# A gated attention and quantised FFN block: probabilities split into f16 parts and transposed by DMA

## The diff under test

The normalised probabilities are no longer transposed in f32 by TensorE. They are scaled by 4096 and written as an f16 high part (ScalarE) and an f16 low part (VectorE for five units of eight, GpSimd for three); 16 DMA transposes of 128x1024 f16 for each batch entry put both into the layout that the product with V takes, and two more transpose xq, which TensorE did. V is split into f16 parts too, and that product becomes three f16 products instead of one in f32: 96 matmuls for each entry where there were 64. The three layernorm applications move from VectorE to ScalarE, the subtraction kv_lo moves to GpSimd. The two banks of the removed transpose become a second pair of score banks. K and Q are single-buffered. All engines get new orders, iteration t handles entries t to t-5, and there are 37 iterations where there were 36. All DMA transposes are issued from SyncE's queue, with the loads and stores. The diff, cut to its core:

```diff
+        k_h, k_l = sb("k_h", [P, DT, 2 * S], F16), sb("k_l", [P, DT, 2 * S], F16)
+        q_h, q_l = sb("q_h", [P, DT, S], F16), sb("q_l", [P, DT, S], F16)
+        v_h, v_l = sb("v_h", [P, 2, KT, D], F16), sb("v_l", [P, 2, KT, D], F16)
         probs = sb("probs", [P, 2, 2, 2 * S])
+        p_split = sb("p_split", [P, 2, 2, 2 * 2 * S], F16)
+        pT = sb("pT", [P, 2, 2, 2 * KT, S], F16)
...
         gen = pb("gen", [P, GEN, 512])
-        sim_ps = pb("sim_ps", [P, 2, 512])
-        pT_ps = pb("pT_ps", [P, 2, KT, P])
+        sim_ps = pb("sim_ps", [P, SIMS, 2, 512])
         pv_ps = pb("pv_ps", [P, 512])
 
...
@@ sync
+            def transpose_hi(b, s):
+                sp.wait_ge(sig.p_hi, UNITS * b + s + 1)
+                sp.sem_inc(sig.passed, 1)
+                if due(PAIRS * b + s // TT - 1):
+                    sp.wait_ge(sig.pv_psum, PAIRS * b + s // TT - 1)
+                    sp.sem_inc(sig.passed, 1)
+                qt = s % TT
+                sp.dma_start_transpose(pT[:, s // TT % 2, 0, :, qt * P:(qt + 1) * P], p_split[:, s % 2, 0, :]).then_inc(sig.pT_hi_landed[s % 2], 16)
...
@@ tensor
-            def transpose_probs(t, s, par):
-                lag, unit = finished_unit(t, s)
-                n = UNITS * (t - lag) + unit
-                pe.wait_ge(sig.p_normed, 2 * (n + 1))
-                if due(n):
-                    pe.wait_ge(sig.pT_ready, n)
-                for h in range(2):
-                    for kt in range(KT):
-                        mm = nc.tensor.transpose(pT_ps[:, h, kt, :], probs[:, unit % 2, h, kt * P:(kt + 1) * P], identf[:, :])
-                mm.then_inc(sig.pT_psum, 1)
-
...
+            def pv(b, pair, k):
+                if at(b, 0) and pair == 0:
+                    pe.wait_ge(sig.wmean_ready, 2)
+                pe.wait_ge(sig.v_lo, KT * (b + 1))
+                for landed in (sig.pT_hi_landed[0], sig.pT_hi_landed[1], sig.pT_lo_landed[0], sig.pT_lo_landed[1]):
+                    pe.wait_ge(landed, landings(b, TT * pair))
                 if due(PAIRS * b + pair):
                     pe.wait_ge(sig.oT_lo, PAIRS * b + pair)
                 for kt in range(KT):
-                    for h in range(2):
-                        c = (2 * pair + h) * DH
-                        mm = nc.tensor.matmul(pv_ps[DH * h:DH * h + DH, 0:S], v32[:, k, kt, c:c + DH], pT[:, h, kt, :],
-                                              start=(kt == 0), stop=(kt == KT - 1))
+                    for i, (vv, hl) in enumerate(((v_h, 0), (v_l, 0), (v_h, 1))):
+                        for h in range(2):
+                            c = (2 * pair + h) * DH
+                            mm = nc.tensor.matmul(pv_ps[DH * h:DH * h + DH, 0:S], vv[:, k, kt, c:c + DH], pT[:, pair % 2, hl, KT * h + kt, :],
...
@@ scalar
+                    act.wait_ge(*lo_made(b, s - 2))
                 for h in range(2):
-                    nc.scalar.activation(probs[:, s % 2, h, :], sim_ps[:, h, :], ACT.Exp, bias=nmax[:, s % 2, h:h + 1], scale=1.0,
+                    nc.scalar.activation(probs[:, s % 2, h, :], sim_ps[:, s % SIMS, h, :], ACT.Exp, bias=nmax[:, s % 2, h:h + 1], scale=1.0,
...
+            def sums_scale(b, s):
+                act.wait_ge(sig.exp_done, 2 * (UNITS * b + s + 1))
+                nc.scalar.activation(sums_sc[:, s % 2, :], psums[:, s % 2, :], ACT.Copy, scale=1.0 / P_SC).then_inc(sig.sums_scaled, 1)
+
+            def probs_hi(b, s):
+                act.wait_ge(sig.rinv_ready, UNITS * b + s + 1)
+                if due(UNITS * b + s - 1):
+                    act.wait_ge(sig.pT_hi_landed[s % 2], landings(b, s - 2))
+                for h in range(2):
+                    mm = nc.scalar.activation(p_split[:, s % 2, 0, h * 2 * S:(h + 1) * 2 * S], probs[:, s % 2, h, :], ACT.Copy, scale=rinv[:, s % 2, h:h + 1])
+                mm.then_inc(sig.p_hi, 1)
+
...
+            def probs_split(b, s):
                     nc.scalar.activation(probs[:, s % 2, h, :], probs[:, s % 2, h, :], ACT.Copy, scale=rinv[:, s % 2, h:h + 1]) \
+                nc.scalar.activation(p_split[:, s % 2, 0, :], probs[:, s % 2, :, :].rearrange("p h n -> p (h n)"), ACT.Copy).then_inc(sig.p_hi, 1)
...
+            def normalised(dst, src, rs, sh, done):
+
+                for tt in range(TT):
+                    nc.scalar.activation(dst[:, tt, :], src[:, tt, :], ACT.Identity, bias=sh[:, tt:tt + 1], scale=rs[:, tt:tt + 1]).then_inc(done, 1)
...
@@ vector
+            def probs_lo(b, s):
+                dve.wait_ge(sig.p_hi, UNITS * b + s + 1)
+                if due(UNITS * b + s - 1):
+                    dve.wait_ge(sig.pT_lo_landed[s % 2], landings(b, s - 2))
+                for h in range(2):
+                    part = slice(h * 2 * S, (h + 1) * 2 * S)
+                    lo = nc.vector.scalar_tensor_tensor(p_split[:, s % 2, 1, part], probs[:, s % 2, h, :], rinv[:, s % 2, h:h + 1],
+                                                        p_split[:, s % 2, 0, part], ALU.mult, ALU.subtract)
+                lo.then_inc(sig.p_lo, 1)
...
+            def v_lo_(b, j, k):
+                low(bank("v", j), v_l[:, k, j, :], v_h[:, k, j, :], 1.0 / W_SC, sig.v_hi, KT * b + j + 1, sig.v_lo)
...
@@ gpsimd
+            def kv_lo(b, j):
+                pool.wait_ge(sig.kvT_hi, 4 * b + j + 1)
+                part, tok = j % 2, slice(S * (j // 2), S * (j // 2) + S)
+                nc.gpsimd.tensor_tensor(kvT_l[:, 2 * part:2 * part + 2, tok], zT[:, j % 2, :, :], kvT_h[:, 2 * part:2 * part + 2, tok], ALU.subtract) \
+                    .then_inc(sig.kvT_lo, 1)
...
+            def probs_lo_pool(b, s):
+                pool.wait_ge(sig.p_hi, UNITS * b + s + 1)
+                if due(UNITS * b + s - 1):
+                    pool.wait_ge(sig.pT_lo_landed[s % 2], landings(b, s - 2))
+                nc.gpsimd.tensor_tensor(p_split[:, s % 2, 1, :], probs[:, s % 2, :, :].rearrange("p h n -> p (h n)"), p_split[:, s % 2, 0, :], ALU.subtract) \
+                    .then_inc(sig.p_lo_pool, 1)
```

More of the change, by code:

```diff
@@ L201, in build @@
             v_psum = sem("v_psum")
-            v_ready = sem("v_ready")
+            v_hi = sem("v_hi")
+            v_lo = sem("v_lo")
             sim_psum = sem("sim_psum")
@@ L298, in iterations @@
         def iterations(eng, iteration, weights=None):
-            for t in range(FIRST, LOOP0):
+            for t in range(0, LOOP0):
                 if weights:
@@ L335, in _, with constants @@
         def _(sp):
[L336 to L340, removed]
+            def constants():
                 with nc.allow_non_contiguous_dma(reason="small vectors, once"):
@@ L372, in iteration @@
-                if live(t, 3):
[L373 to L377, removed]
+                    transpose_hi(t - 2, 0)
+                if live(t, 0):
+                    load_ctx(t)
@@ new lines, in iteration @@
+                if live(t, 2):
+                    transpose_lo(t - 2, 0)
+                    transpose_hi(t - 2, 1)
+                    transpose_lo(t - 2, 1)
+                if live(t, 5):
+                    store(t - 5, 1, 1 - par)
+                if live(t, 0):
+                    load_x(t)
+                if at(t, 0):
+                    constants()
+                if live(t, 2):
+                    transpose_hi(t - 2, 2)
+                    transpose_lo(t - 2, 2)
+                    load_residual(t - 2)
+                    transpose_hi(t - 2, 3)
+                    transpose_lo(t - 2, 3)
+                    transpose_hi(t - 2, 4)
+                    transpose_lo(t - 2, 4)
@@ L404, in weights @@
                     pe.wait_ge(sig.const_ready, 1)
-                if t != 2:
+                if t != WEIGHTS:
                     return
-                pe.wait_ge(sig.k_lo, 2 * DT)
-                pe.wait_ge(sig.q_lo, 2 * 2)
-                pe.wait_ge(sig.v_ready, KT + KT // 2)
                 n = 0
+                for b in range(WEIGHTS):
+                    for use, part, lag, reader, per_row, count in USES:
+                        if lag is not None and b - lag >= 0:
+                            pe.wait_ge(reader, per_row * (b - lag) + count)
                 pe.wait_ge(sig.w_rounded, 2)
@@ new lines, in iteration @@
+                if live(t, 3):
+                    pv(t - 3, 3, 1 - par)
+                if live(t, 5):
+                    f2(t - 5, 1, 0)
+                    f2(t - 5, 1, 1)
+                    f2(t - 5, 1, 2)
+                if live(t, 1):
+                    xT(t - 1, 0)
+                if live(t, 2):
+                    v(t - 2, 3)
+                if live(t, 5):
+                    f2(t - 5, 1, 3)
+                if live(t, 2):
+                    sim(t - 2, 4)
+                    sim(t - 2, 5)
@@ new lines, in iteration @@
+                if live(t, 1):
+                    xT(t - 1, 1)
+                if live(t, 3):
+                    wo(t - 3, 0)
+                if live(t, 1):
+                    v(t - 1, 0)
+                if live(t, 3):
```

(339 more changed lines are left out.)

900 lines of the change are left out of this document (297 added, 603 removed).

## The program it belongs to

```python
# x, ctx: (32, 256, 512) f32; 8 heads of 64
xn = layernorm(ctx, gm, bm)
ln = layernorm(_layernorm(x), gl, bl)
q = (ln @ Wq) ; k, v = split(concat([xn, ln], -2) @ Wkv)     # 256 queries, 512 keys
attn = softmax(einsum('bhid,bhjd->bhij', q / scale, k))      # scale = 64 ** -0.5
x = x + tanh(g_xattn) * (einsum('bhij,bhjd->bhid', attn, v) @ Wout)
h = bit_linear(_layernorm(x), w1)       # int8 activations, ternary weights, 512 -> 2048
h = silu(depthwise_conv1d(h, conv_w, conv_b))                # 3 taps along the sequence
x = x + tanh(g_ffn) * bit_linear(h, w2)                      # 2048 -> 512
```

## Baseline

| | us |
|---|---|
| time, median of 3 runs | 2396.43 (2394.97 to 2396.79) |
| profiled execution, its own time | 2402.74 |
| span of its trace | 2400.9 |
| TensorE busy (matmul) | 2294.2 |
| VectorE busy | 1927.5 |
| ScalarE busy | 1644.1 |
| GpSimd busy | 892.1 |

### One profiled run, no edit

How to read it: one execution, slowest core, us unless ns; L and a number is a source line. 1 busy time by engine, 2 the same in 40 slices (tenths; PEclk the granted TensorE clock), 3 DMA queues, 4 the chain that set the end, 5 groups by cost and what they waited for, 6 DMA issues and landing times.

```text
span 2400.9 us, 45378 instructions
## 1 busy us (share of the span) xinstructions
PE 2294.2 (96%) x15176; PEld 1342.4 (56%) x15176; DVE 1927.5 (80%) x3469; ACT 1644.1 (68%) x2986; POOL 892.1 (37%) x847
## 2 busy tenths in 40 slices
PE   5799999999999999999999999999999999999865
PEld 2456555655555555555555556555555655555432
DVE  3567888888888888888887888888788878888787
ACT  5647767777766777776677777667767766776641
POOL 1402434323443432344443244444324444332344
PEclk9899999999999999999999999999999999999986
DMA  7010100011110001111001111000111100010000
GB/s 246 18 36 19 36 27 20 28 36 37 36 37 27 15 32 36 37 36 37 22 16 37 36 37 36 29 27 19 37 36 37 36 28 28 19 36 19 18 18 18
DMA packets 46331, 83.21 MB, mean 35 GB/s; under 512 B 9184, under 2 KB 9184, under 8 KB 45536
## 3 DMA queue, kind: packets, MB, share of 16 engines
q1 hardware_dynamic: 43440, 71.36, 8.9%
q10 hardware_dynamic: 2608, 8.39, 0.9%
HBM read 62.96 MB, written 16.78 MB: 33 GB/s over the span
## 4 chain that ended last, share of the span: by engine, by line
PE 88%; DVE 5%; ACT 3%; issue 2%; DMA 1%; SPq 0%; DVEq 0%; POOL 0%; ACTq 0%
PE gen L389 13%; PE gen L390 13%; PE gen L391 13%; PE pT_ps L454 10%; PE pv_ps L468 10%; PE gen L584 9%; PE gen L575 9%; PE sim_ps L442 8%; PE gen L480 2%; PE gen L559 1%; DVE late L1087 1%; DVE wT L949 1%; PE gen L543 1%; ACT probs L719 1%; DVE late L1080 0%
## 5 line engine op out<-in xcount | busy, mean ns | idle before, releaser
L1305 POOL TENSOR_SCALAR late<-late,cw,cb 128x256 f32<-128x256 f32 x512 | 449.8, 888 | 579.0 <-DVE late L1080 498.3
L1322 POOL TENSOR_TENSOR late<-late,sc 128x1024 f32<-128x1024 f32 x126 | 315.9, 2529 | 488.3 <-ACT sc L793 488.3
L719 ACT ACTIVATE probs<-sim_ps,nmax 128x512 f32<-128x512 f32 x512 | 346.5, 686 | 89.5 <-DVE nmax L992 89.1
L992 DVE TENSOR_REDUCE nmax<-sim_ps 128x2 f32<-128x1024 f32 x256 | 311.5, 1217 | 106.7 <-PE sim_ps L442 105.1
L725 ACT ACTIVATE probs<-probs,rinv 128x512 f32<-128x512 f32 x512 | 340.1, 716 | 17.8 <-DVE rinv L999 17.8
L735 ACT ACTIVATE pT<-pT_ps 128x1024 f32<-128x1024 f32 x256 | 260.8, 1019 | 104.3 <-PE pT_ps L454 99.9
L454 PE MATMUL pT_ps<-identf,probs 128*128 128x128 f32 x2048 | 276.6, 278 | 3.5 <-ACT probs L725 3.5
L575 PE MATMUL gen<-xqT,wT 128*128 128x256 bf16 x2048 | 269.8, 276 | 5.8 <-DVE late L1080 3.6
L454 PEld LDWEIGHTS pT_ps<-identf,probs 128*128 128x128 f32 x2048 | 226.7, 141 | 76.2 <-issue 51.0
L1087 DVE SCALAR_TENSOR_TENSOR late<-late,cw 128x256 f32<-128x256 f32 x512 | 233.0, 495 | 28.5 <-issue 28.2
L468 PE MATMUL pv_ps<-pT,v 128*64 128x256 f32 x2048 | 249.3, 385 | 0.0
(11 more groups left out here) (121 smaller groups left out, 4062.2 us busy)
## 6 DMA issues: line engine op xcount, KB each, us to landing
cin<-in_ctx SPq DMA_DIRECT2D x32, 512.0 KB, 3.4
xin<-in_x SPq DMA_DIRECT2D x32, 512.0 KB, 3.4
late<-in_x SPq DMA_DIRECT2D x32, 512.0 KB, 3.7
out<-late SPq DMA_DIRECT2D x64, 256.0 KB, 2.2
late<-in_L_ffn_w ACTq DMA_DIRECT2D x1, 4096.0 KB, 17.9
wT<-in_L_xattn_Wkv SPq DMA_DIRECT2D x1, 2048.0 KB, 13.1
late<-in_L_ffn_w ACTq DMA_DIRECT2D x1, 2048.0 KB, 8.6
wT<-in_L_ffn_w ACTq DMA_DIRECT2D x1, 2048.0 KB, 8.4
```

What stands on the lines that cost most here:

```text
L719: nc.scalar.activation(probs[:, s % 2, h, :], sim_ps[:, h, :], ACT.Exp, bias=nmax[:, s % 2, h:h + 1], scale=1.0, accum_out=psums[:, s % 2, ...
L1305: nc.gpsimd.tensor_scalar(y[:, c, :], u[:, j % 4, c % 2, 1:S + 1], cw[:, c, 1:2], cb[:, c:c + 1], ALU.mult, ALU.add) \
L1322: nc.gpsimd.tensor_tensor(silus(i), silus(i), rows(), ALU.mult) \
```

## On the chip

The edit cost 0.65% of the run time.

| | before | after |
|---|---|---|
| time, median, us | 2395.99 | 2410.7 (2409.63 to 2415.12) |
| profiled execution's span, us | 2400.9 | 2413.3 |
| TensorE busy, us | 2294.2 | 2030.9 |
| VectorE busy, us | 1927.5 | 2217.3 |
| ScalarE busy, us | 1644.1 | 1650.2 |

The ratio after to before is 1.0065, with a 95% interval of 1.0048 to 1.0083. The change makes the kernel slower by 0.65%, where 2210 us was forecast. TensorE lost 263 us of work and VectorE gained 290, so that the bound moved from one engine to the other. From one int16 cast to the same one eight entries later it is 566.57 us after and 562.28 us before, a period of 70.8 us where it was 70.3.

A forecast was written before the change was run, and what follows sets the result against it. TensorE bounded the loop before; after, TensorE and VectorE at about 61 us each plus waits give a period of 63.5 to 64 us. 32 x 64 + 162 = 2210 us, range 2135 to 2330 with 8 chances in 10.

The forecast's parts named there:

- TensorE bounds the loop before, and loses about 9 us an entry: Steady loop: TensorE busy 559.3 of 560 us; loses P transposes, 8.65 us an entry, and about 0.6 us for xq.
- The product of P and V in f16 parts: TensorE, product with V: 48 f16 pairs an entry at 0.16 us, 7.7 us, against 7.8 us in f32.
- VectorE's list grows to 60 or 61 us an entry: VectorE, steady loop: from 58.4 us a period, minus norms and kv_lo, plus 9.5 us of low parts, to 60 to 61.
- ten halves of probs_lo at about 0.68 us each: VectorE's low parts of P: with four v_lo, at about 0.68 us each, they add 9.5 us an entry.
- GpSimd, from 27 us, stays below 45 us: GpSimd, steady loop: its work per period grows from 27 us but stays below 45 us.
- 2.5 us as saved by moving that step: VectorE's context norm: giving it up was put at 2.5 us less a period.
- Period 63.5 to 64 us, 2210 us: Steady loop and whole kernel: two engines at 61 us plus waits give 63.5 to 64 us; 32 x 64 + 162 = 2210.
- The 2.5 to 3 us for waits: Steady loop: waits remain with two engines at 61 us, one order each and three gen banks, so 63.5 to 64 us.
- The time outside 32 periods: Outside the steady periods: 154 us before, plus some 8 for one more iteration, 162 us in the sum.
- The strongest way to a slower kernel is the DMA transposes: SyncE's one queue: transposes at twice 2.2 us, one by one, give a 75 us period, about 2560 us; slower overall: 0.10.

## Afterwards

### Why the prediction was wrong

The main cause of the result is that VectorE loses about 9 us an entry standing still beside GpSimd's operations. VectorE's busy time is 2217.3 us in the kernel after and 1933.6 us in the kernel whose GpSimd operations treat an eighth of their columns, with the same list of VectorE instructions: 283.7 us, or 8.9 us for each of 32 entries. The time differs by 300.8 us (2410.7 against 2109.94). Of the 283.7 us, the ten low-part operations on P that an entry has on VectorE (probs_lo) make 373.5 - 241.0 = 132.5 us, and the convolution taps 600.7 - 480.9 = 119.8 us. The period of 70.8 us is thus VectorE's list of 59.5, 8.8 of standing still and 2.5 in which it is not busy. The kernel with the short operations was 12% faster than the kernel before; it also leaves out most of GpSimd's work, so that the 17 us beyond VectorE's 283.7 can come from results that are ready earlier. With the loss the gain on TensorE is used up and the kernel is 0.65% slower.

- **TensorE bounds the loop before, and loses about 9 us an entry.** This held within about 1 us. Its busy time was 559.3 of 560 us, and it fell by 263 us in all, 8.2 us an entry. The product of P and V in f16 parts was put at 7.7 us an entry, 0.16 us a pair. Its 744 matmuls in 560 us are busy for 46.5 us, 0.125 us a pair and 6.0 us an entry, so that this term was 1.7 us too large. Where VectorE was not held up, TensorE came to 545.8 / 560 x 61.3 = 59.7 us of the 61 forecast.
- **VectorE's list grows to 60 or 61 us an entry.** This is the step that failed. The list itself was right, 543.35 / 560 x 61.3 = 59.5 us where GpSimd is short. The term that failed is its price beside this GpSimd: "ten halves of probs_lo at about 0.68 us each". The 0.68 us was the measured mean of an operation of the same shape that reads one operand from PSUM. With both operands in SBUF it takes 0.73 us alone and 1.21 us on average in the kernel after. The taps, whose instructions the change does not touch, were left at their old 0.50 us and rose to 0.65 and 0.60. Standing still beside GpSimd was no term of the sum; it measured 8.8 us a period.
- **GpSimd, from 27 us, stays below 45 us, with nothing more said of it.** The number was right (319.3 / 560 x 70.8 = 40.4 us). What was missing is what its operations do to VectorE. The trace before already showed a sign of it: an f32 layernorm step of VectorE had a mean of 1278 ns for one input and of 578 for the other.

```profile
L970 DVE TENSOR_SCALAR xin<-xin,xmv,xrs 128x512 f32<-128x512 f32 x8 | 4.3, 578 | 0.0
```

One slow pair of it ran while GpSimd scaled hidden rows, VectorE and then GpSimd in the kernel before:

```profile
1036.09 2.44 DVE L970 TENSOR_SCALAR cin<-cin,cmv,crs 128x512 f32<-128x512 f32 x2
```

```profile
1030.20 7.59 POOL L1322 TENSOR_TENSOR late<-late,sc 128x1024 f32<-128x1024 f32 x3
```

The prediction counted 2.5 us as saved by moving that step and did not ask why it was slow. VectorE then was not busy for 17% of the stretch and could take such stalls in; after the change it is not busy for 4%.

- **Period 63.5 to 64 us, 2210 us.** Wrong: 70.8 us. The 2.5 to 3 us for waits held: VectorE is not busy for 2.5 us of the period. The time outside 32 periods is 2410.7 - 32 x 70.8 = 145 us where 162 was forecast. With one-input GpSimd operations the period was 63.9 us and the time 2187.5 us, close to the forecast only by luck: VectorE was busy for 62.0 us of that period, some of it still standing still.
- **The strongest way to a slower kernel is the DMA transposes, if one lands in twice the 2.2 us of a plain transfer and they run one by one.** The kernel did get slower, but not for this. Those of P land in 3.2 us and not in 4.4, SyncE needs 1.2 us to issue one, and none of the long waits in the steady stretch is for them; the kernel with short GpSimd operations has all 18 of them in each entry and ran in 2109.94 us.

The behaviour itself is in the Trainium skill, page SBUF — State Buffer, section "Who interferes with whom": VectorE and GpSimd share one pair of SBUF ports, which one of them holds for a whole instruction while the other is blocked; on VectorE's side this concerns instructions with two SBUF inputs, beside a GpSimd instruction that reads SBUF, and some one-input forms, while reductions stay free. This case's traces agree: probs_lo of 0.73 us takes up to 2.89 us beside a scaling of 2.6 us, VectorE's one-input rounding of the hidden rows, put beside the scaling by a wait, up to 2.16 us where it took 0.68, the row maximum stays at 1.21 us, and the low part of K, with one operand in PSUM, at 0.68 us.

What stays open is the split between the kind of GpSimd's operation and its length. With the hidden scaling in two one-input passes of the old total length, the kernel took 2335 us, between 2255 us with one pass and 2411 us with the two-input form; the operations on P kept the mean that they had with one pass, 0.98 us, which speaks for the length of the single operation. Smaller gaps of the kernel after, 2.5 us of each period in which VectorE is not busy, were not looked into.

### What to carry to other kernels

Before work is moved to GpSimd because it is idle, or to VectorE because it has slack, list which VectorE operations have two SBUF operands, and price them beside GpSimd: in the worst case here, 2.89 us where 0.73 is the least, one waited out nearly a whole GpSimd operation of 2.6 us. One-input casts and conversions belong on the list too: the two that met the scaling here were slowed. A spread between the least and the mean duration of one group of equal shapes is the sign of it, and it does not show as a wait. If the two must run together, short GpSimd operations cost less, and so can one wait that moves the GpSimd operation away from them; here such a wait alone made the kernel 78 us faster, though VectorE's next operation, also held up, took part of the gain back. An operand in PSUM kept its duration here (0.68 us), but moving one there for this purpose was not tried.

### What the runs showed of the hardware

GpSimd's product of 128x1024 f32 takes 2.56 us on average with two SBUF inputs and 1.35 us with one input and a constant. Tiny operations are caught too: one of VectorE's tensor_scalar operations on 128x2 has a mean of 618 ns over the kernel after, and 170 ns where only the two operations that the change gave to GpSimd are made one-input. With VectorE as the bound, TensorE's granted clock was 0.97 on average in the steady stretch, where 1.00 is 2.4 GHz and where it had been 1.00; it was 1.00 again in the kernel of 2109.94 us. What the lower clock cost was not separated: TensorE was not busy for 12% of the stretch, but it makes 20% of the chain of work that ended last.
